# VectorE takes part of the last tiles' gating, and the queries' sums are placed earlier in the schedule

## The edit

In the tables the groups of the queries' sums get earlier places: by three to four places in all of them, three more in the scatter, one at a new place (Q_FIRST) between the experts' first hidden layer and the first transposes. Of the last block's multiplication by the gates (two halves of four tiles), the second half moves from GpSimd to VectorE, and so do the multiply and the add of the last four tiles. The stores of the last eight tiles alternate between the two engines' tiles. Two loads and stores of SyncE's queue stand at earlier tiles.

```diff
@@ -48,19 +48,21 @@
 Q_UNITS = {48: 1, 50: 2, 51: 3, 56: 4, 60: 5, 62: 6, 63: 7, 65: 8, 67: 9, 69: 10, 70: 11, 73: 12, 78: 13, 81: 14, 82: 15, 83: 16,
      111: 17, 115: 18, 120: 19, 121: 20, 123: 21, 125: 22, 127: 23, 128: 24, 130: 25, 132: 26, 137: 27, 140: 28, 142: 29,
      144: 30, 146: 32}
-Q_SCATTER = 40
-Q_ROWS = {29: 33, 34: 34, 39: 35, 44: 36, 49: 37, 54: 38, 59: 39}
-Q_HALVES = {1: 41, 2: 42, 3: 44, 4: 45, 5: 46, 6: 48, 17: 49, 18: 51, 19: 52, 20: 53, 21: 54, 22: 55, 23: 57, 24: 58, 25: 59, 26:
-     60, 27: 61, 28: 64, 39: 65, 40: 66, 41: 67, 42: 68, 43: 69, 44: 71, 45: 72, 46: 73, 47: 74, 48: 75, 49: 77, 50: 78, 51:
-     80, 62: 81, 63: 82, 64: 84, 65: 85, 66: 86, 67: 87, 68: 88, 69: 90, 70: 91, 71: 92, 72: 93, 73: 94, 74: 96}
-Q_LAST = {4: 97, 6: 98, 7: 99, 8: 100, 10: 101, 11: 102, 12: 103, 14: 104, 15: 105, 16: 106, 18: 107, 19: 108, 20: 109, 22: 110,
-     23: 111, 24: 112, 35: 113, 36: 114, 38: 115, 39: 116, 40: 117, 42: 118, 43: 119, 44: 120, 46: 121, 47: 122, 48: 123, 50:
-     124, 51: 125, 52: 126, 54: 127, 55: 128}
-Q_TILES = {7: 97, 9: 98, 10: 99, 11: 100, 13: 101, 14: 102, 15: 103, 17: 104, 18: 105, 19: 106, 21: 107, 22: 108, 23: 109, 25: 110,
-     26: 111, 27: 112, 38: 113, 39: 114, 41: 115, 42: 116, 43: 117, 45: 118, 46: 119, 47: 120, 49: 121, 50: 122, 51: 123, 53:
-     124, 54: 125, 55: 126, 57: 127, 58: 128}
-G_STORE5, G_HEADS7, G_STORE6 = 1, 6, 30
+Q_SCATTER = 42
+Q_FIRST = 43
+Q_ROWS = {25: 33, 29: 34, 33: 35, 38: 36, 42: 37, 46: 38, 50: 39, 54: 40, 58: 41, 62: 42}
+Q_HALVES = {0: 44, 1: 45, 2: 46, 3: 48, 13: 49, 14: 50, 15: 51, 16: 52, 17: 53, 18: 55, 19: 56, 20: 57, 21: 58, 22: 59, 23: 61, 24:
+     62, 25: 64, 36: 65, 37: 66, 38: 67, 39: 69, 40: 70, 41: 71, 42: 72, 43: 74, 44: 75, 45: 76, 46: 77, 47: 78, 48: 80, 59:
+     82, 60: 83, 61: 84, 62: 85, 63: 86, 64: 88, 65: 89, 66: 90, 67: 91, 68: 92, 69: 94, 70: 96}
+Q_LAST = {1: 97, 2: 98, 3: 99, 5: 100, 6: 101, 7: 102, 9: 103, 10: 104, 11: 105, 13: 106, 14: 107, 15: 108, 17: 109, 18: 110, 19:
+     111, 21: 112, 31: 113, 33: 114, 34: 115, 35: 116, 37: 117, 38: 118, 39: 119, 41: 120, 42: 121, 43: 122, 45: 123, 46:
+     124, 47: 125, 49: 126, 50: 127, 51: 128}
+Q_TILES = {4: 97, 5: 98, 6: 99, 8: 100, 9: 101, 10: 102, 12: 103, 13: 104, 14: 105, 16: 106, 17: 107, 18: 108, 20: 109, 21: 110,
+     22: 111, 24: 112, 34: 113, 36: 114, 37: 115, 38: 116, 40: 117, 41: 118, 42: 119, 44: 120, 45: 121, 46: 122, 48: 123, 49:
+     124, 50: 125, 52: 126, 53: 127, 54: 128}
+G_STORE5, G_HEADS7, G_STORE6 = 1, 3, 26
 KEPT = NG - B
+SHARED = NG - HB
 LN_EPS = 1e-5
 RMS_EPS = 1e-6
 NORM_MIN = 1e-12
@@ -258,7 +260,7 @@
         pair_in0 pair_in1 pair_in2 pair_in3 pair_w scat0 scat1 scat2 scat3
         xe_in0 xe_in1 w1_e0 w1_e1 w2_e0 w2_e1 x_tr x_ev wt_done h_full sq_done var_done r_done t_done t_tr g_done y_full y_ev y_out0 y_out1
         fx_in0 fx_in1 fx_in2 fx_in3 fx_in4 fx_in5 fx_in6 fx_in7 ga0 ga1 ga2 ga3 ga4 ga5 ga6 ga7 fsum fneg fctr fsum2 fvar frstd z_norm fmul z_ready z_silu
-        og_in0 og_in1 oT_in og_done s_full s_free ax_in0 ax_in1 ax_in2 ax_in3 a_mul res_done out0 out1 out2 out3""".split()
+        og_in0 og_in1 oT_in og_done s_full s_free ax_in0 ax_in1 ax_in2 ax_in3 a_mul res_done og_last last_mul last_done out0 out1 out2 out3""".split()
         s = {n: sem(n) for n in names}
 
         def ring(name, n=RING):
@@ -525,7 +527,10 @@
                     sp.dma_start(residual_of(g), tile_of(x, g)).then_inc(fx_in_s[g % FRING], 16)
 
             def out_store(g):
-                sp.wait_ge(s["res_done"], g + 1)
+                if g < SHARED:
+                    sp.wait_ge(s["res_done"], g + 1)
+                else:
+                    sp.wait_ge(s["last_done"], g - SHARED + 1)
                 sp.dma_start(tile_of(out, g), z_of(g)).then_inc(out_s[g % RING], 16)
 
             def og_load(tau):
@@ -569,8 +574,9 @@
                     res_load(g)
             store_o(NB - 1)
             oT_load(NB - 1)
-            for g in range(KEPT, NG):
-                out_store(g)
+            for b in range(HB):
+                out_store(SHARED + b)
+                out_store(KEPT + b)
             for sl in range(RING):
                 sp.wait_ge(out_s[sl], NG // RING * 16)
 
@@ -735,6 +741,7 @@
             for j in range(KC):
                 rows_in(0, j)
             hidden(0)
+            queries(Q_FIRST)
             for u in range(2 * TILES):
                 turn(u)
                 if u + 1 < 2 * TILES:
@@ -750,7 +757,9 @@
             pe.wait_ge(s["tables_done"], 1)
             for n in range(NG):
                 tau, b = n // B, n % B
-                if b % HB == 0:
+                if n == SHARED:
+                    pe.wait_ge(s["og_last"], 1)
+                elif b % HB == 0:
                     pe.wait_ge(s["og_done"], tau * 2 + b // HB + 1)
                 if n >= 2:
                     pe.wait_ge(s["s_free"], n - 1)
@@ -940,6 +949,7 @@
             takes(Q_SCATTER)
             rows_ev(0, (0, 1))
             squares(0)
+            takes(Q_FIRST)
             for u in range(2 * TILES):
                 gelu(u)
                 if u + 1 < 2 * TILES:
@@ -1185,9 +1195,8 @@
                     gated((i + 1) // B, (i + 1) // HB % 2)
                 if 4 <= i < KEPT + 4:
                     product(i - 4)
-            for half in range(2):
-                gated(NB - 1, half)
-            for n in range(KEPT, NG):
+            gated(NB - 1, 0)
+            for n in range(KEPT, SHARED):
                 product(n)
 
 
@@ -1573,6 +1582,19 @@
                     dispatch()
 
 
+            dve.wait_ge(s["og_in1"], 16 * (NB // 2))
+            dve.wait_ge(s["oT_in"], 32 * NB)
+            V.tensor_tensor(og[:, 1, :, HT:], og[:, 1, :, HT:],
+                            oT_v[:, :, HB:, :].rearrange("p g b t -> p g (b t)"), ALU.mult).then_inc(s["og_last"], 1)
+            for n in range(SHARED, NG):
+                dve.wait_ge(s["z_silu"], n + 1)
+                dve.wait_ge(s["s_free"], n + 1)
+                V.tensor_tensor(z_of(n), z_of(n), s_sb[:, n % RING, :], ALU.mult).then_inc(s["last_mul"], 1)
+                dve.wait_ge(s["last_mul"], n - SHARED + 1)
+                dve.wait_ge(fx_in_s[n % FRING], 16 * (NG // FRING + 1))
+                V.tensor_tensor(z_of(n), z_of(n), residual_of(n), ALU.add).then_inc(s["last_done"], 1)
+
+
 # ---- launch: one core ----
 def kernel(**inputs):
     import numpy as np
```

## The program it belongs to

```python
def step(S, inp):
    qt, kt, vt, at, bt = inp
    v_hat = jnp.einsum('bij,bi->bj', S, kt)
    err = vt - v_hat
    S = at[:, None, None] * S + bt[:, None, None] * (kt[:, :, None] * err[:, None, :])
    o = jnp.einsum('bij,bi->bj', S, qt)
    return (S, o)
...
O = O * lax.rsqrt(jnp.mean(O * O, -1, keepdims=True) + EPS) * rms_w[None, :, None, :]
O = (O * g).transpose(0, 2, 1, 3).reshape(Bx, Tx, H * DV)
return O @ Wo
...
h = jnp.einsum('td,edh->teh', xf, w1) + b1
h = _ln(h, ln1_g, ln1_b)
h = jax.nn.gelu(h, approximate=False)
y = jnp.einsum('teh,ehd->ted', h, w2) + b2
out = jnp.einsum('ted,te->td', y, combine)
out = _ln(out + xf, ln_g, ln_b)
...
s = _L0_attn_ref(xn, ...)
g = _silu(_L0_ffn_ref(xn, ...))
x = x + s * g
```

## Where the time went without the edit

| what | value |
|---|---|
| median of 3 runs | 2813.03 us (2807.34 to 2813.52) |
| the profiled execution, its time | 2807.18 us |
| its span | 2805.4 us |
| VectorE busy | 2612.6 us, 93% |
| TensorE matmul busy | 1991.2 us, 71% |
| GpSimd busy | 1113.9 us, 40% |
| ScalarE busy | 1068.2 us, 38% |
| chain that ended last, by engine | VectorE 64%, TensorE 16%, issue 8%, DMA 7%, GpSimd 3% |

### Profiler output for the unedited kernel

One profiled execution on the slowest core, in us unless ns is written; L12 is line 12 of the kernel. 1 busy time (PEld: TensorE's weight loads), 2 busy tenths in 40 slices (PEclk: granted clock), 3 DMA queues, 4 the chain that ended last, 5 costly groups with the idle time before them and its releaser, 6 DMA issues.

```text
span 2805.4 us, 35474 instructions
## 1 busy us (share of the span) xinstructions
PE 1991.2 (71%) x11430; PEld 1330.0 (47%) x11430; DVE 2612.6 (93%) x4243; ACT 1068.2 (38%) x2730; POOL 1113.9 (40%) x1132
## 2 busy tenths in 40 slices
PE   2979999999950338889997999789981545215442
PEld 1434665456620325646764677547750435204441
DVE  7289899999999996899999999999999999999994
ACT  4545334544110004445444544454442323222332
POOL 5141012201008761241114111321118898897776
PEclk9989999999975669999998999999995777557776
DMA  7459522322214773223322332223214544333432
GB/s 183 133 182 281 161 79 72 98 85 76 91 51 122 207 212 100 72 79 115 111 71 81 106 127 73 79 91 134 80 48 104 134 105 94 90 75 72 96 79 75
DMA packets 287202, 303.47 MB, mean 108 GB/s; under 512 B 31860, under 2 KB 264088, under 8 KB 282792
## 3 DMA queue, kind: packets, MB, share of 16 engines
q1 hardware_dynamic: 262440, 267.56, 31.2%
q0 software_dynamic: 24576, 33.64, 5.8%
HBM read 170.87 MB, written 130.24 MB: 107 GB/s over the span
## 4 chain that ended last, share of the span: by engine, by line
DVE 64%; PE 16%; issue 8%; DMA 7%; POOL 3%; ACT 1%; SPq 1%; POOLq 0%; ACTq 0%; DVEq 0%
DVE work L1472 9%; DVE d_ps L1463 9%; DVE work L1458 8%; DVE prod_q L1492 8%; PE t_ps L583 5%; PE h_ps L583 4%; DMA xs_scratch<-row_flat,posi 3%; PE q_ps L644 3%; DVE d_ps L1482 3%; DVE work L1467 2%; DMA row_flat<-xh_scratch 2%; DVE wu L1427 2%; DVE work L1423 2%; DVE work L1398 1%; DVE work L1335 1%
## 5 line engine op out<-in xcount | busy, mean ns | idle before, releaser
L644 PE MATMUL q_ps<-prod_q,ident 128*128 128x128 f32 x4096 | 570.0, 306 | 412.7 <-DVE prod_q L1492 323.5
L644 PEld LDWEIGHTS q_ps<-prod_q,ident 128*128 128x128 f32 x4096 | 551.8, 220 | 442.4 <-DVE prod_q L1492 338.8
L1122 POOL TENSOR_SCALAR svar<-ssq 128x1 f32<-128x1 f32 x156 | 83.2, 534 | 816.2 <-ACT xhl L904 814.5
L1472 DVE TENSOR_TENSOR work<-work 128x512 f32<-128x512 f32 x512 | 368.5, 720 | 0.6
L1463 DVE TENSOR_REDUCE d_ps<-work 128x32 f32<-128x512 f32 x512 | 351.5, 687 | 0.3
L1458 DVE TENSOR_TENSOR work<-d_ps,wu 128x512 f32<-128x512 f32 x512 | 351.5, 687 | 0.3
L1492 DVE TENSOR_TENSOR prod_q<-d_ps,qg 128x1024 f32<-128x1024 f32 x256 | 311.8, 1218 | 38.4 <-PE q_ps L644 38.4
L1477 DVE TENSOR_REDUCE delta<-work 128x128 f32<-128x512 f32 x512 | 346.3, 676 | 0.3
L730 PE MATMUL y_ps<-wp,passing 128*128 128x256 f32 x1248 | 309.2, 391 | 0.6 <-ACT passing L921 0.6
L1136 POOL DMA_INDIRECT row_flat<-ys_scratch,posi x128 | 245.7, 1919 | 52.7 <-DMA row_flat<-ys_scratch,posi 20.9
L583 PE MATMUL h_ps<-xT,wp 128*128 128x512 f16 x1152 | 263.3, 387 | 0.0
(11 more groups left out here) (228 smaller groups left out, 3424.8 us busy)
## 6 DMA issues: line engine op xcount, KB each, us to landing
qkv_scratch<-passing SPq DMA_DIRECT2D x96, 256.0 KB, 2.5
kqv<-qkv_scratch SPq DMA_DIRECT2D x24, 1024.0 KB, 8.7
xs_scratch<-zeros SPq DMA_DIRECT2D x39, 514.0 KB, 4.2
xT<-xs_scratch SPq DMA_DIRECT2D x39, 514.0 KB, 5.2
wp<-w_scratch SPq DMA_DIRECT2D x39, 512.0 KB
wp<-in_w SPq DMA_DIRECT2D x39, 512.0 KB
ys_scratch<-row_flat SPq DMA_DIRECT2D x78, 256.0 KB, 2.3
row_flat<-xh_scratch SPq DMA_DIRECT2D x128, 128.0 KB, 2.9
```

Source lines behind the costliest of these rows:

```text
L644: last = nc.tensor.matmul(q_ps[:, 0:QG * DH * CH].rearrange("p (k x) -> p k x", k=QG), ident[:, :], src[:, :, i, :], start=i == 0, stop=i ...
L1472: at_o[h] = step(V.tensor_tensor(po[h], kg[:, n, :, :].rearrange("p (o i) c -> p o i c", o=1).broadcast_to(JIC), bc_mid(uj[:, n, h * HJ:(h ...
```

## Expected

The prediction took VectorE's recurrence as the bound, then the closing tiles on GpSimd and ScalarE ahead of the last store. It summed 15 us at the store and 4 us behind it: 2813 - 19 = 2794 us, 8 in 10 between 2783 and 2806.

## Timing with the edit

New time over old: 0.9927, so faster.

| | before | after |
|---|---|---|
| median, first comparison | 2813.05 us (4 runs) | 2791.31 us (2787.87 to 2794.65, 4 runs) |
| ratio (of the means) | | 0.9927, 95% interval 0.9908 to 0.9947 |
| median, second comparison, other runs | 2808.78 us (10 runs) | 2793.54 us (2793.02 to 2796.21, 5 runs) |
| ratio (of the means) | | 0.9945, 95% interval 0.9927 to 0.9963 |
| profiled span | 2805.4 us | 2792.9 us |

The kernel is faster by 21.7 us in the first comparison and by 15.2 us in the second; both intervals hold 0.9927 to 0.9947, that is 15 to 20 us. The two profiled executions are only 12.5 us apart; the one before, at 2807.2 us, lies at the fast end of its runs, and the one after, at 2794.65 us, is the slowest of its four. VectorE is done 38.6 us earlier, but the store of what it made gains 10.4.

The account below looks back on a forecast made before the run.

Parts of the forecast that it names:

- both of its terms: End of the kernel: 15 us gained at the last output's store, 4 us behind it, 19 us in sum.
- Both waits go: 33.6 us, VectorE ends at 2737 instead of 2771.: Experts' beginning: VectorE's waits of 23.0 us (41st sum) and 10.6 us (48th) vanish, so its last output finishes at 2737.
- The store of the last output, behind the closing tiles, becomes the bound, at 2760: 15 of 33.6 us reach the end.: Kernel's end: the store queues behind GpSimd's and ScalarE's closing tiles, so it leaves at 2760, gaining 15 us.
- This second term: Closing tiles: a few us saved that they lost to waiting for VectorE's sums, part of the 15 us at the store.
- A GpSimd operation takes 1.33 us beside a working VectorE and 0.72 us without it, some 2 us a tile.: Closing tiles: no longer sharing with a working VectorE saves some 2 us a tile for about four tiles.
- ScalarE's waits hold the scatter back by 2 to 3 us, repaid by two sums fewer in the experts.: Scatter: the 40th sum, needing chunk 79, delays ScalarE 2 to 3 us; two sums of 3.8 us each leave the experts.
- The route to a slower kernel that I named: Too-early sums stretch scatter and experts 10 us, store leaves at 2785: 2819 us; chance of slower by over 0.2%: 0.04.
- Four tiles and half the gates in parallel give 4 us.: Behind the last store: four of GpSimd's last eight tiles (1.48 us each) and half the gates move to VectorE, saving 4 us.

## Review

### Why the prediction was right

The forecast was 2794 us and the measured times are 2791.3 and 2793.5 us. Its reasoning held in the main, but both of its terms were too large: 15 us at the store and 4 behind it, where the two profiles show 10.4 and 2.1. That the time comes so near owes something to luck: the medians differ by 21.7 and 15.2 us, the profiled executions by 12.5.

**The main cause.** VectorE's recurrence bounds this kernel up to its last output, and at the experts' beginning it stood still for 23.0 us (its ring of four buffers was full until TensorE summed the 41st group) and 10.6 us (a block's end, until the 48th sum was out). With three more sums done ahead of the experts both waits are gone, and VectorE is done 38.6 us earlier; 10.4 us of that reach the store. That this is the cause is shown by parts. VectorE's share of the last tiles alone gave 0.9991 (0.9975 to 1.0008); the new tables alone 0.9967 (0.9952 to 0.9982); the whole change with only the sums up to the 48th at new places 0.9958 (0.9938 to 0.9978), which is as much as all tables together give, though VectorE waited 22.0 us again in the next block.

**"Both waits go: 33.6 us, VectorE ends at 2737 instead of 2771."** It ended at 2732.3, 38.6 us earlier; 2.8 us of that arose before VectorE's last routing operation at 833 us, ahead of everything that the change touches. From there on ("from the mark" below) it is 35.8 us. Right.

**"The store of the last output, behind the closing tiles, becomes the bound, at 2760: 15 of 33.6 us reach the end."** It was issued at 2764.79, 32.5 us after VectorE was done; 10.4 us were gained, 7.6 from the mark. That the store would be the bound was right. The 15 us were made up of about 8 us for sharing less with VectorE (next paragraph) and, as the rest, some 7 us of waits for VectorE's sums that the closing tiles would be spared. This second term is the one that failed: the waits gave back next to nothing. ScalarE copies a sum out at a fixed tile, and waits there if VectorE hasn't made it. The change moved these places three to four tiles earlier in tile order, as far as VectorE moved ahead. The tiles so kept their old times (GpSimd's reciprocal root of the fifth last tile starts at 2743.61 us, before at 2745.12, and from the mark 1.3 us later than before), VectorE alone moved ahead, and when the last sum was out nine tiles remained where five had. Those take 62.0 us to the store; five take 32.4, about the time in which VectorE finishes its output anyway. With the closing places of before (and the two loads and stores tied to them) and all else of the change, the kernel took 2776.7 us (0.9883, 0.9852 to 0.9914), the last sum was followed by the store after 32.3 us, and VectorE's end by the store after 4.2 us. In all four profiles with the closing places of before the store is 4.2 us behind VectorE's end; in all four with the new places, and the store last in the queue, 32.5 to 33.3 us.

**"A GpSimd operation takes 1.33 us beside a working VectorE and 0.72 us without it, some 2 us a tile."** The row was misread, yet the size came out. After 2732.34 us VectorE is idle until 2774.86, and the operations at 2741.53 and 2742.93 still take 1.33 and 0.72 us. What the slow ones have in common is that they start while the gather issued just before on GpSimd is still in its 1.6 us; in the tiles that issue no gather they take 0.72. Other operations are the ones that sharing made slow, beside VectorE's work on its last output: two reciprocal roots of 0.55 us took 2.60 and 2.65 us before, and each ended 0.4 us after the VectorE operation beside it. From the fifth last tile's root to the store, the same 22 operations of GpSimd take 29.0 us in all before and 19.5 after, and the stretch takes 30.1 and 21.2 us. It takes 30.0 to 30.1 us in all four profiles with the closing places of before, where VectorE's last output falls into it, and 21.1 to 21.2 us in all four with the new places and the store last in the queue, where it is over. So sharing gave 8.9 us (read from the traces; no run varied it alone), where the forecast had about 8; less the 1.3 us by which the fifth last tile came later from the mark, that is the store's 7.6. The good number for this term was luck, since the row behind it shows something else. With the closing places of before the 8.9 us are paid again, but the fifth last tile comes 29.0 us sooner than in the change, which leaves the 20 us measured.

**"ScalarE's waits hold the scatter back by 2 to 3 us, repaid by two sums fewer in the experts."** ScalarE did wait, up to 10.1 us at one row tile, and its last row tile came 2.4 us later from the mark, as forecast: it had released three row tiles at once behind the wait. The experts did not begin later, though, 214.6 us after the mark against 215.3, and kernels that are alike up to there differ by 5 us and more at that point, so a delay of 2 to 3 us could not be seen there. The repayment did not come: TensorE waited 28.7 us for VectorE in the experts against 11.3, and the stage took 1061 us instead of 1046. It cost nothing that shows: with the experts' places one half later TensorE waited 12.9 us, the stage took 1046 us again, and the store stood 33.3 us behind VectorE's end, as in a second profile of the change (33.2); and with the closing places of before the experts ended 10.7 us later from the mark than in that second profile, and the store came 20 us sooner. The route to a slower kernel that I named, a late closing stage, is thus real as a wait and void as a cost, as long as VectorE's sums hold the closing tiles.

**"Four tiles and half the gates in parallel give 4 us."** 2.1 us. The 4 us were not worked out: four tiles at the 1.48 us given and half the gates at 2.34 would be 8.3. But with two engines at the tiles the pace is set by TensorE's products and ScalarE's copies-out, one every 0.86 us in the trace after. From the start of the last tile's copy-out to the last operation's end it saves 3.2 us (5.3 us before, 2.1 us after). But the gates cost 1.07 us more: GpSimd's half takes 3.41 us when VectorE's starts with it, 2.34 us before, and 2.34 us again with the last output's store put ahead in SyncE's queue, where VectorE had done its half 13 us earlier. The Trainium skill, "SBUF — State Buffer", section "SBUF: two separate sides", says that the two engines share a pair of ports as an exclusive lock, also against a VectorE operation with two inputs in SBUF, so that the later one stands still for the whole instruction; the trace agrees, with 1.07 us lost beside an operation of 1.23 us.

**What stays open.** The profiled executions differ by 12.5 us and by 9.7 from the mark, the medians by 21.7 and 15.2. VectorE's wait in the first blocks varies from 10 to 21 us between executions of kernels that are alike there, so single profiles can be off by that much; why it varies wasn't tried. With the closing places of before VectorE's end is 9.3 us later from the mark than in a second profile of the change (1907.1 against 1897.8), without a wait to show for it. Most of that lies in one operation, VectorE's product of two tiles (`work<-work`, 128x512): 0.68 us in the experts, but in the closing tiles, from 1270 to 1860 us after the mark, 0.945 us in the mean of 123 there and 0.880 in the mean of 126 in the change, 7 to 8 us in all. The product takes longest beside GpSimd's multiplication by the gates: one of 3.83 us, at 2200.92, ends 0.6 us after it. That GpSimd's work is the cause is read from such pairs; no run varied it alone. The effect of the two loads and stores of SyncE's queue that moved with the closing places wasn't tried apart either.

### What to carry to other kernels

When one engine's work is slotted into others by fixed places, making that engine faster moves only itself: ask at each place who will now be waiting, and how much work stands after the last place. Count the work that remains behind the last hand-over against the time the bounding engine still needs; here five tiles fitted behind it, with the store 4.2 us after VectorE's end, and nine put it 28 us further behind that end, which cost 17 us in the medians and 20 from the mark. And an engine's lead shows its worth only at the first thing that is released by it: measure the distance from its end to that release before and after. Before a slow row is taken as the price of sharing, look for the same row where the other engine is idle.

### What the runs showed of the hardware that was not expected

- A 128x256 operation on GpSimd that starts inside the 1.6 us of an indirect gather issued before it takes 1.31 to 1.33 us, and 0.72 us otherwise, with VectorE idle in both cases.
- A 128x1024 product on GpSimd takes 2.34 us alone and, in six runs, 3.41 us when one of 1.23 us starts on VectorE at the same moment; the one on VectorE keeps its 1.22 to 1.23 us.
- A gather that adds to rows already on the chip, 128 rows of 1 KB, took 3.8 to 3.9 us from issue to landing with VectorE idle, and the next gather of the same tile waits for it: half of the 7.5 us that a closing tile takes with VectorE idle.
- A 128x1 operation on GpSimd, 0.55 us beside an idle VectorE, took 2.60 and 2.65 us beside VectorE operations of 2.70 and 2.29 us, and ended 0.4 us after them.
- It goes the other way too: VectorE's 128x512 product of two tiles, 0.68 us in the experts, takes 0.83 to 0.95 us in the mean in five profiles of the closing tiles (1270 to 1860 us after the mark), single ones up to 5.9 us, while its product of the same size that reads `d_ps` keeps 0.69 us.
